# Keys and values of a second attention made in the preceding expert stage, kept in DRAM and loaded per batch

### What is the reference?

```python
x = x + tanh(g_xattn[0]) * attention0(layernorm(x), ctx, ctx)   # 16 heads of 8, with biases
x = x + tanh(g_ffn[0])   * moe0(layernorm(x))                   # shared expert + top 2 of 8 experts, 128 -> 512 -> 128
x = x + tanh(g_xattn[1]) * attention1(layernorm(x), ctx, ctx, mask)
x = x + tanh(g_ffn[1])   * moe1(layernorm(x))                   # 8 experts, the last chosen one counts

# attention1: 16 heads of 64
qh, kh, vh = split(q @ Wq), split(k @ Wk), split(v @ Wv)        # Wq, Wk, Wv: 128 x 1024
dots = einsum('bhid,bhjd->bhij', qh, kh) * SCALE
dots = where(mask | causal, -float_max, dots)
out = einsum('bhij,bhjd->bhid', softmax(dots), vh)
return merge(out) @ Wo + bo
```

### Which lines change?

The keys and values of all 16 batches are made in the first expert stage, in three portions: two batches ahead of the stage's first transposes, eight between the shared expert and the tiles, six behind the last tile. Batches 2 to 15 come first, pass through two staging buffers and are stored in DRAM, 1 MB each, by ScalarE's DMA queue; batches 0 and 1 come last and stay in SBUF. The second attention loads keys and values of a batch, 512 KB each, into one of two buffers once the batch before it in the buffer has used them; it has no key and value projections left. Its attention outputs are evicted from PSUM by ScalarE instead of VectorE. The loads of the second attention's weights and of the whole context move from the expert stage to the end of the first attention's queue. z shares its space with the shared expert's hidden layer. The function of the first attention is written out for the first layer alone, with the same instructions as before; that part of the diff is left out here.

```diff
-EARLY = 3
+KV_FIRST, KV_SECOND = 2, 8
+KV_ORDER = list(range(2, B)) + [0, 1]
...
@@ first attention, sync queue, at its end
+            for dst, src in [(k.wk1[:, :], w['wk1']), (k.wv1[:, :], w['wv1']), (k.ctxT[:, :, :], w['ctxT'].rearrange('b d s -> d b s')), (k.causal[:, :], w['causal']), (k.hidden[:, :, :], w['mask'].partition_broadcast(128)), (k.wq1[:, :], w['wq1']), (k.wo1[:, :, :], w['wo1']), (k.bo1[:, :], w['bo1'].partition_broadcast(128))]:
+                sp.dma_start(dst, src).then_inc(k.att1_in, 16)
...
@@ second attention, sync queue
-            for b in range(EARLY, B):
-                q = b % 2
-                if b >= EARLY + 2:
-                    sp.wait_ge(v_made, 2 * (b - 1 - EARLY))
-                sp.dma_start(ctxT[q][:, :], w["ctxT"][b]).then_inc(ctx_in[q], 16)
-                e = b - EARLY
+            for b in range(2, B):
+                q, n = b % 2, KV_ORDER.index(b)
+                sp.wait_ge(k.kv_stored[n % 2], 16 * (n // 2 + 1))
+                sp.wait_ge(sc_made, 2 * (b - 2) + 2)
+                sp.dma_start(kT[q][:, :, :].rearrange("p c s -> p (c s)"), k.kv[b][:, 0:INNER]).then_inc(k_in[q], 16)
+                sp.wait_ge(o_made, 2 * (b - 2) + 2)
+                sp.dma_start(v[q][:, :], k.kv[b][:, INNER:]).then_inc(v_in[q], 16)
+                e = b - 2
...
@@ second attention, TensorE
                 turn_probs(b, q, 0)
-                if makes_k:
-                    project_k(i + 1, b + 2, q, 0)
                 if before:
-                    values(b - 1, 1 - q, 1)
+                    values(i - 1 + par, b - 1, 1 - q, 1)
                 if ahead:
                     turn_x(b + 2, q)
                 if runs(b, 1):
-                    scores(b + 1, 1 - q, 1)
+                    scores(i + par, b + 1, 1 - q, 1)
                 turn_probs(b, q, 1)
                 if ahead:
                     project_q(b + 2, q, 0)
                 if before:
                     project_out(b - 1, 1 - q)
-                if makes_k:
-                    project_k(i + 1, b + 2, q, 1)
                 turn_probs(b, q, 2)
                 if ahead:
                     project_q(b + 2, q, 1)
-                values(b, q, 0)
+                values(i, b, q, 0)
                 turn_probs(b, q, 3)
-                if makes_v:
-                    project_v(b + 1, 1 - q, 0)
                 if ahead:
-                    scores(b + 2, q, 0)
-                if makes_v:
-                    project_v(b + 1, 1 - q, 1)
+                    scores(i + 1, b + 2, q, 0)
...
@@ second attention, ScalarE (take_k and take_v are gone; VectorE's take_o is gone)
+            def take_o(b, q, half):
+                act.wait_ge(o_made, 2 * b + half + 1)
+                if not early(b, 2):
+                    act.wait_ge(y_made, b - 1)
+                nc.scalar.activation(oT[q][:, G * half:G * half + G, :], o_ps[:, :, :], ACT.Copy).then_inc(o_ready, 1)
...
                 take_pT(b, 0)
-                if makes_k:
-                    take_k(b + 2, q, 0)
                 if following:
                     exponentials(b + 1, 1 - q, 0)
+                if before:
+                    take_o(b - 1, 1 - q, 1)
...
                 if following:
                     exponentials(b + 1, 1 - q, 2)
+                take_o(b, q, 0)
                 take_pT(b, 3)
...
@@ first expert stage, TensorE
+            def keys_values(first_n, last_n):
+                pe.wait_ge(k.att1_in, 16 * 8)
+                for n in range(first_n, last_n):
+                    keys = k.ctxT[:, KV_ORDER[n], :]
+                    for part in range(4):
+                        m = 4 * n + part
+                        if m >= 4:
+                            pe.wait_ge(k.kv_taken, m - 3)
+                        if part < 2:
+                            for c in range(4):
+                                at = 128 * (4 * part + c)
+                                mm = nc.tensor.matmul(sup_ps[part][:, 128 * c:128 * c + 128], k.wk1[:, at:at + 128], keys,
+                                                      start=True, stop=True)
+                        else:
+                            at = 512 * (part - 2)
+                            mm = nc.tensor.matmul(sup_ps[part][:, :], keys, k.wv1[:, at:at + 512], start=True, stop=True)
+                        mm.then_inc(kv_made, 1)
+
+            if first:
+                keys_values(0, KV_FIRST)
             pe.wait_ge(consts, 16 * NC)
             turn_group(0)
...
             if first:
                 pe.wait_ge(shared_in, 32)
+                pe.wait_ge(k.kv_taken, 4 * KV_FIRST)
                 shared_up(0)
...
+                keys_values(KV_FIRST, KV_FIRST + KV_SECOND)
+                pe.wait_ge(k.kv_taken, 4 * (KV_FIRST + KV_SECOND))
                 pe.wait_ge(sdn_taken, GROUPS)
...
             all_tiles(step, pe)
+            if first:
+                pe.wait_ge(hT_ready, NT)
+                keys_values(KV_FIRST + KV_SECOND, B)
...
@@ first expert stage, ScalarE (called where TensorE calls keys_values)
+            def take_keys_values(first_n, last_n):
+                for n in range(first_n, last_n):
+                    b, j = KV_ORDER[n], n % 2
+                    if 2 <= n and b >= 2:
+                        act.wait_ge(k.kv_stored[j], 16 * (n // 2))
+                    for part in range(4):
+                        act.wait_ge(kv_made, 4 * n + part + 1)
+                        if b >= 2:
+                            dst = stage[j][:, 512 * part:512 * part + 512]
+                        elif part < 2:
+                            dst = k.kT[b][:, 4 * part:4 * part + 4, :].rearrange("p c s -> p (c s)")
+                        else:
+                            dst = k.v[b][:, 512 * (part - 2):512 * (part - 2) + 512]
+                        nc.scalar.activation(dst, sup_ps[part][:, :], ACT.Copy).then_inc(k.kv_taken, 1)
+                    if b >= 2:
+                        act.wait_ge(k.kv_taken, 4 * n + 4)
+                        act.dma_start(k.kv[b], stage[j][:, :]).then_inc(k.kv_stored[j], 16)
```

More of the change, by code:

```diff
@@ new lines, in first_attention_phase @@
+def first_attention_phase(nc, k, w):
+    scale = float(np.float32(1.0) / np.sqrt(np.float32(DK)))
+    OC = 1
+    gate = 0
+    with ExitStack() as ctx:
+        t = Tools(nc, ctx, 'att0', k.used)
+        wo, bo, wq, wk, wv, bqkv, headmask = (k.wo0, k.bo0, k.wq0, k.wk0, k.wv0, k.bqkv0, k.headmask)
+        bq = t.sb('bq', [128, 1])
+        bv = t.sb('bv', [128, S])
+        ctxT = [t.sb(f'ctxT{i}', [128, S]) for i in range(2)]
+        xn = [t.sb(f'xn{i}', [128, D]) for i in range(2)]
+        xnT = [t.sb(f'xnT{i}', [128, S]) for i in range(2)]
+        qT = [t.sb(f'qT{i}', [128, U, S]) for i in range(2)]
+        kraw = [t.sb(f'kraw{i}', [128, S]) for i in range(2)]
+        kT = [t.sb(f'kT{i}', [128, G, S]) for i in range(2)]
+        v = [t.sb(f'v{i}', [128, G, U, G, DK]) for i in range(2)]
+        oT = [t.sb(f'oT{i}', [128, OC, S]) for i in range(2)]
+        probs = [t.sb(f'probs{i}', [128, G, S]) for i in range(2 * U)]
+        low = [t.sb(f'low{i}', [128, G]) for i in range(2 * U)]
+        total = [t.sb(f'total{i}', [128, G]) for i in range(2 * U)]
+        inv = [t.sb(f'inv{i}', [128, G]) for i in range(2 * U)]
+        PB = 2 * U
+        pT = [t.sb(f'pT{i}', [128, G, S]) for i in range(PB)]
+        sc_ps = [t.ps(f'sc_ps{i}', [128, G, S]) for i in range(4)]
+        t_ps = [t.ps(f't_ps{i}', [128, G, S]) for i in range(1)]
+        SB, TB = (len(sc_ps), len(t_ps))
+        q_ps = t.ps('q_ps', [128, G, S])
+        kv_ps = q_ps
+        o_ps = t.ps('o_ps', [128, G, S])
+        y_ps = t.ps('y_ps', [128, G, S])
+        weights = k.att0_in
+        ctx_in = [t.sem(f'ctx_in{i}') for i in range(2)]
+        norm_own = t.sem('norm_own')
+        var_ready = t.sem('var_ready')
+        rstd_ready = t.sem('rstd_ready')
+        base_own = t.sem('base_own')
+        base_ready = t.sem('base_ready')
+        xn_ready, xnT_made, xnT_ready = (t.sem('xn_ready'), t.sem('xnT_made'), t.sem('xnT_ready'))
+        q_made, q_ready = (t.sem('q_made'), t.sem('q_ready'))
+        v_made, v_ready = (t.sem('v_made'), t.sem('v_ready'))
+        sc_made, low_ready = (t.sem('sc_made'), t.sem('low_ready'))
+        exp_done, pT_made, pT_ready = (t.sem('exp_done'), t.sem('pT_made'), t.sem('pT_ready'))
+        inv_ready, probs_ready = (t.sem('inv_ready'), t.sem('probs_ready'))
+        o_made, o_ready = (t.sem('o_made'), t.sem('o_ready'))
+        y_made, x_ready, stats_ready = (t.sem('y_made'), t.sem('x_ready'), t.sem('stats_ready'))
+        zeros_set, bq_ready = (t.sem('zeros_set'), t.sem('bq_ready'))
+        k_made, kraw_ready, k_ready = (t.sem('k_made'), t.sem('kraw_ready'), t.sem('k_ready'))
+        bv_ready, bv_made, bo_full = (t.sem('bv_ready'), t.sem('bv_made'), t.sem('bo_full'))
@@ L268, in x_transpose @@
                 pe.wait_ge(xn_ready, b + 1)
[L269 to L272, removed]
```

(160 more changed lines are left out.)

459 lines of the change are left out of this document (93 added, 366 removed).

### Where does the old version spend its time?

One profiled execution on the slowest core, in us unless ns is written; L12 is line 12 of the kernel. 1 busy time (PEld: TensorE's weight loads), 2 busy tenths in 40 slices (PEclk: granted clock), 3 DMA queues, 4 the chain that ended last, 5 costly groups with the idle time before them and its releaser, 6 DMA issues. The chain is left out here.

```text
span 709.3 us, 15171 instructions
## 1 busy us (share of the span) xinstructions
PE 552.6 (78%) x4514; PEld 442.5 (62%) x4515; DVE 390.7 (55%) x973; ACT 341.5 (48%) x1090; POOL 356.2 (50%) x361
## 2 busy tenths in 40 slices
PE   1799999986993799960679889888989884603996
PEld 1366666655681699960568777767777764502995
DVE  4477887863830143424567666766666684430553
ACT  1799999952422234320335555454545452121563
POOL 3666666642377144444576454555445463062344
PEclk9999999995997799995779999999999999555999
DMA  2012221305011122214100111111000200023131
GB/s 89 4 53 64 73 69 52 99 26 191 11 54 53 46 69 67 74 48 145 66 1 2 50 49 50 48 52 48 4 4 4 86 1 9 0 74 105 54 109 38
DMA packets 32058, 37.95 MB, mean 54 GB/s; under 512 B 7057, under 2 KB 24465, under 8 KB 31601
## 3 DMA queue, kind: packets, MB, share of 16 engines
q1 hardware_dynamic: 28240, 29.13, 13.4%
q0 software_dynamic: 3776, 8.31, 3.3%
HBM read 29.12 MB, written 13.92 MB: 61 GB/s over the span
## 5 line engine op out<-in xcount | busy, mean ns | idle before, releaser
L1103 POOL TENSOR_TENSOR att_probs<-att_probs,att_low 128x512 f32<-128x512 f32 x64 | 66.5, 1040 | 107.6 <-DVE att_low L1147 107.6
L521 ACT ACTIVATE att_probs<-att_sc_ps,att_low 128x128 f32<-128x128 f32 x256 | 89.9, 382 | 1.6 <-DVE att_low L671 1.2
L617 POOL TENSOR_TENSOR att_probs<-att_probs,att_inv 128x512 f32<-128x512 f32 x64 | 66.5, 1039 | 47.5 <-DVE att_inv L697 47.4
L1578 POOL DMA_INDIRECT slots<-ffn_rowbuf,ffn_slot x48 | 48.8, 1018 | 55.3 <-ACT ffn_rowbuf L1509 21.2
L1464 PE MATMUL ffn_bank<-ffn_xt,ffn_upw 128*128 128x128 f32 x496 | 71.1, 289 | 2.3 <-ACT ffn_xt L1529 1.5
L322 PE MATMUL att_sc_ps<-att_kT,att_qT 128*128 128x512 f32 x128 | 70.1, 635 | 0.6 <-issue 0.6
L1108 POOL TENSOR_TENSOR att_probs<-att_probs,att_inv 128x512 f32<-128x512 f32 x64 | 66.6, 1040 | 4.7 <-DVE att_inv L1153 4.7
L1474 PE MATMUL ffn_bank<-kept_wdn,ffn_hT 128*128 x496 | 68.1, 281 | 0.4 <-ACT ffn_hT L1542 0.2
L1529 ACT ACTIVATE ffn_xt<-ffn_bank 128x128 f32<-128x128 f32 x62 | 17.2, 278 | 105.3 <-PE ffn_bank L1452 105.3
L1464 PEld LDWEIGHTS ffn_bank<-ffn_xt,ffn_upw 128*128 128x128 f32 x496 | 64.0, 202 | 5.1 <-ACT ffn_xt L1529 2.9
L1474 PEld LDWEIGHTS ffn_bank<-kept_wdn,ffn_hT 128*128 128x128 f32 x496 | 61.0, 194 | 1.8 <-issue 1.1
(11 more groups left out here) (186 smaller groups left out, 1162.0 us busy)
## 6 DMA issues: line engine op xcount, KB each, us to landing
kept_wup<-in_up SPq DMA_DIRECT2D x16, 256.0 KB, 2.9
kept_wdn<-in_down SPq DMA_DIRECT2D x16, 256.0 KB, 3.4
ffn_xin<-slots SPq DMA_DIRECT2D x23, 128.5 KB, 2.2
ffn_xin<-slots SPq DMA_DIRECT2D x39, 65.0 KB
slots<-in_padding SPq DMA_DIRECT2D x8, 260.0 KB, 3.7
slots<-in_padding SPq DMA_DIRECT2D x8, 257.0 KB, 3.6
ffn_z<-outs SPq DMA_DIRECT2D x8, 256.0 KB, 4.2
att_ctxT<-in_ctxT SPq DMA_DIRECT2D x29, 64.0 KB, 1.7
```

Of the source, the lines that this page charges most:

```text
L521: last = nc.scalar.activation(p[:, hh, :], src[:, hh, :], ACT.Exp, bias=low[U * q + g][:, hh:hh + 1], scale=-1.0, accum_out=total[U * q + ...
L617: nc.gpsimd.tensor_tensor(p, p, wide(inv[U * q + g][:, :], S), ALU.mult).then_inc(probs_ready, 1)
L1103: nc.gpsimd.tensor_tensor(p, p, wide(low[U * q + g][:, :], S), ALU.subtract).then_inc(shifted, 1)
L1578: nc.gpsimd.indirect_dma_start(slots_dram.rearrange("t s c -> (t s) c"), bass.IndirectOffsetOnAxis(slot[p][:, b:b + 1], 0), rowbuf[p][:, b ...
```

### How long did it take before?

| | |
|---|---|
| median of 3 runs | 710.98 us (710.6 to 712.31) |
| the profiled execution's own time | 711.14 us |
| its span | 709.3 us |
| busy: TensorE, VectorE, ScalarE, GpSimd | 552.6, 390.7, 341.5, 356.2 us |
| first attention, until TensorE's last output projection ends | 160.2 us |
| second attention, TensorE's first to last instruction | 336.5 to 595.4 us |
| busy in 440 to 460 us: TensorE, VectorE, ScalarE, GpSimd | 18.21, 13.91, 10.41, 10.01 of 20 us |
| DMA share of its 16 engines, 440 to 460 us | 13%, 43 GB/s |
| granted clock (share of full): 160 to 180, 220 to 240, 320 to 340, 440 to 460 us | 0.50, 0.57, 0.50, 1.00 |

### Faster or slower?

Run time went down by 4.3%.

The changed kernel takes 680.7 us (median of 4 runs, 678.96 to 684.56), the kernel before 711.64 us (median of 4): the ratio is 0.9566, 95% interval 0.9515 to 0.9617, about 31 us less. It is faster, as forecast, but 0.7 us above the upper end of the range and 25.7 us above the predicted time.

The account below looks back on a forecast made before the run. TensorE was taken to set the second attention's pace, VectorE next. From 711 us, 58 us for thirteen steps and 3 for batch 15's values come off, 8 of losses are added, 3 for the clock come off: 655 us, range 638 to 680.

Parts of the forecast that it names:

- TensorE sets the pace: Second attention before the change: TensorE bounds the 16.07 us step, 1.40 us of it waiting for the context transfer; VectorE comes next.
- The new step takes 11.6 us: Second attention: with two engines at 10 to 11 us, in-order queues and single banks, the step falls to 11.6 us.
- Thirteen steps at 16.07 us: Second attention: 13 steps of 16.07 us become 13 of 11.6 us, a gain of 58 us.
- batch 15's values: Second attention, the step after the thirteen: no longer making these values there gains about 3 us.
- Six batches fit into the gap before the second attention, 4 us lost: The 22.82 us gap takes six batches, about 21 us; their stores meet the expert outputs' reload, losing 4 us.
- Eight batches ahead of the tiles, 4 us lost: First expert stage: eight batches take 28 us from 207.9, first tile at 234.16; stores on two buffers may stretch that.
- A TensorE kept busy holds its clock through both gaps, 3 us: Waits of the first expert stage and before the second attention: busy TensorE should keep its clock, worth 3 us.
- The strongest way to the other side: Store and reload traffic stalls expert stage and scores: steps stay 15.5 us, stage loses 15 us, 718 us; slower 0.04.
- the 8 us of the forecast: Summed loss: about 4 us in the first expert stage before its tiles, another 4 us before the second attention.

### Why was the prediction right in direction and wrong in size?

**The main cause of the gain.** TensorE set the pace of the second attention, and the change took the key and value projections out of its steps. With these projections, their evictions by ScalarE and the context loads taken out of the kernel before and put nowhere, it took 671.81 us against 712.3 us, a gross gain of 40.5 us. The change realised 31 us net (680.7 us against 711.64). The forecast that TensorE sets the pace, with 14.3 us of work and 1.4 us of waiting for the context in a step of 16.07 us, and that the projections were the part to remove was right. How much of the 40.5 us the evictions and the context wait have was not measured apart.

**"The new step takes 11.6 us": it took 12.42 us.** This is the step of the prediction that failed most: 13 x 0.82 = 10.7 us. The prediction weighed each engine's work (10.8 us on TensorE, 9.8 us on VectorE) and added under 1 us for in-order queues. In ten steps of the changed kernel, from 410 to 536.7 us, VectorE is busy 94.95 us and TensorE 106.34 us, 9.5 and 10.6 us a step, so the engines' loads were read about right. What was missed is a ring of waits through four queues, which can be followed in one step of the changed kernel's timeline (start us, duration us, what, [idle]):

```profile
480.83 0.35 DVE L872 TENSOR_SCALAR att_xn<-kept_x,kept_mean,kept_rstd 128x128 f32 x1
481.13 0.69 DVE L882 SCALAR_TENSOR_TENSOR att_probs<-att_sc_ps,kept_bias 128x512 f32<-128x512 f32 x1
481.86 0.69 DVE L885 TENSOR_REDUCE att_low<-att_probs 128x4 f32<-128x512 f32 x1
482.62 1.04 POOL L841 TENSOR_TENSOR att_probs<-att_probs,att_low 128x512 f32<-128x512 f32 x1 [0.54 <-DVE att_low L885]
483.70 0.63 ACT L779 ACTIVATE att_probs<-att_probs 128x512 f32<-128x512 f32 x1 [1.46 <-POOL att_probs L841]
484.23 0.58 ACT L785 ACTIVATE att_oT<-att_o_ps 128x512 f32<-128x512 f32 x1
484.71 0.27 ACT L768 ACTIVATE att_xnT<-att_in_ps 128x128 f32<-128x128 f32 x1
485.03 1.16 PE L673 MATMUL att_in_ps<-att_xnT,kept_wq 128*128 128x128 f32 x8 [0.93 <-ACT att_xnT L768]
486.03 1.95 PE L716 MATMUL att_y_ps<-kept_wo,att_oT 128*128 128x128 f32 x16
488.16 0.35 DVE L897 SCALAR_TENSOR_TENSOR kept_x<-att_y_ps,kept_tg,kept_base 128x128 f32 x1 [2.67 <-PE att_y_ps L716]
...
493.43 0.95 DVE L872 TENSOR_SCALAR att_xn<-kept_x,kept_mean,kept_rstd 128x128 f32 x1 [0.44 <-issue]
```

VectorE's first minimum releases GpSimd's shift after 1.79 us, that releases the exponential after 1.08 us, and behind it in ScalarE's queue stand the output eviction and the copy of the turned x, which releases the query projection after 1.33 us. Behind that stands the output projection, for which VectorE waits: 3.13 us later it adds the output to x. The rest of VectorE's step takes 5.27 us, and only then does the next step begin. The sum is 12.6 us, with no engine full. Three of these links are not data that the follower needs: the copy of the turned x needs no exponential, the output projection needs no query projection, and VectorE's remaining minima need no output projection; they only stand behind them in a queue. When VectorE's addition of the output, with the row statistics that follow from it, was moved to the end of its step, and nothing else, the step fell to 11.41 us and the kernel to 666.08 us. That is close to the step that the prediction had put down.

The same move in the kernel before left the time at 711.9 us against 712.3 us. There the wait of VectorE for the output projection existed too, 1.9 us a step, but TensorE set the pace and the wait cost nothing. It could have been read before: a wait off the critical path can become the bound once the bound is taken away.

**"Thirteen steps at 16.07 us": they averaged 15.57 us.** Only eleven of the intervals between the kernel before's output projections were full (16.06 us on average); the first and last of the 13 were 13.38 and 12.36 us, because not all parts of the projections fell into them. That took 13 x 0.50 = 6.5 us from the forecast gain. The further 3 us for batch 15's values did not show: from the fourteenth output projection to the end of the attention the kernel takes 18.86 us, against 18.63 before. The projections are gone from that stretch, but TensorE now waits 2.56 us in it for ScalarE, and behind this wait the granted clock is 0.71 (554.2 to 560 us), where it was 1.00 before.

**"Six batches fit into the gap before the second attention, 4 us lost": 8.7 us were lost.** The gap was read as 22.82 us of free time, but its end held the stage switch: VectorE's last statistics ended at 330.6 us and TensorE's first transpose came at 336.46. And the stores met the reading of the expert outputs harder than forecast: in the changed kernel the last statistics came 24.4 us behind the last tile, in the kernel before 17.0 us. The last of these statistics, before and after:

```profile
329.75 0.87 DVE L1744 BATCH_NORM_STATS2 kept_stats<-kept_x 128x6 f32<-128x128 f32 x4
```

```profile
341.09 0.87 DVE L1495 BATCH_NORM_STATS2 kept_stats<-kept_x 128x6 f32<-128x128 f32 x4
```

DMA issues in 310 to 352 us, in the changed kernel, in the kernel before, and in the changed kernel with the four stores behind the tiles cut from 1 MB to 16 KB (what, queue, count, size, median us to landing):

```profile
kv<-ffn_stage ACTq DMA_DIRECT2D x4, 1024.0 KB, 6.5
ffn_shT_z<-outs SPq DMA_DIRECT2D x8, 256.0 KB, 8.1
```

```profile
ffn_z<-outs SPq DMA_DIRECT2D x8, 256.0 KB, 4.2
```

```profile
ffn_shT_z<-outs SPq DMA_DIRECT2D x8, 256.0 KB, 5.0
```

With the four stores cut the gap fell from 31.5 to 24.85 us and the last statistics came 17.1 us behind the last tile again, so 6.7 us of the loss go with the stores. The remaining 2.0 us go with TensorE's projections, which then end 4.2 us after those statistics; no run took them away. The Trainium skill, "DMA: Bandwidth & Descriptors", section on queues, rings and completion order, says that each DMA engine takes turns between the queues that have work for it; the reads' landing time, 8.1 us beside the stores against 4.2 and 5.0 us without them, agrees with it.

**"Eight batches ahead of the tiles, 4 us lost": right in size, by another way than forecast.** The first tile came 3.5 us later. The prediction let the stores stretch the projections over their two staging buffers. They did not: the eight batches took TensorE 28.2 us, and 28 us was the forecast's work alone. TensorE ended them at 235.20 us, 1.0 us after the old first tile, and then waited 2.45 us for the tile. GpSimd issued the last scatter 0.8 us earlier than before, but the tile loads, which wait for all scatters to land, went out 2.6 us later. The DMA engines' share was 0.74 in 205 to 237 us against 0.20 before, so that the stores held up the scatters is likely, but no run took these stores away. The timelines, before and after:

```profile
229.99 0.95 POOL L1578 DMA_INDIRECT slots<-ffn_rowbuf,ffn_slot  x1 [0.30 <-issue]
232.34 3.66 SPq L1346 DMA_DIRECT2D ffn_xin<-slots  x8
```

```profile
229.15 0.96 POOL L1329 DMA_INDIRECT slots<-ffn_rowbuf,ffn_slot  x1 [0.30 <-issue]
...
234.94 5.78 SPq L1070 DMA_DIRECT2D ffn_xin<-slots  x8
```

**"A TensorE kept busy holds its clock through both gaps, 3 us": at neither.** In the first gap, behind a wait of 1.26 us, the granted clock fell to 0.50 (160.2 to 166 us) although the projections followed. They brought it back sooner: from 168 to 176 us it was 1.00, where the kernel before had 0.50, and from 176 to 180 us it fell once more, to 0.62 and 0.53. The two batches made in the gap cost nothing, and the next projections began 0.9 us earlier, at 207.01 us against 207.88, which is all that shows of the 3 us. At the second attention TensorE had again waited 7.19 us, and its first transpose took 0.45 us as before.

**The strongest way to the other side happened by half.** It held that the traffic would keep the steps at 15.5 us and cost the expert stage 15 us. The stage and the gap behind it did lose 13.9 us, near to that and more than the 8 us of the forecast. The steps were not stalled: with the loads left out, six steps took 74.58 us, the same as with them.

**What the misses add up to.** The step (10.7 us), the count of full steps (6.5), batch 15's values (3) and the gap behind the tiles (4.7) make 24.9 us, and the forecast was 25.7 us too low. The smaller terms, the clock among them, nearly cancel. The terms are read from single executions, so their sum holds to some us only.

**The eviction on ScalarE** is not shown to matter: with it back on VectorE the kernel took 684.48 us, the step 12.50 instead of 12.42 us, and the intervals of the two ratios overlap.

### What carries over to other kernels?

When the busiest engine is relieved, ask which closed chain of waits through the in-order queues sets the next bound: its length is the sum of its links, here 12.6 us, although no engine had more than 10.6 us of work. Look in the profile before for waits that cost nothing yet; moving one consumer behind work that doesn't need it gave 14.6 us here. Work put into an idle gap also meets the gap's transfers: four stores of 1 MB cost 6.7 us in a gap that looked free on TensorE.

### What did the runs show of the hardware?

VectorE's normalisation of one 128x128 tile takes 0.35 us in one step and 0.95 us with 0.44 us of idle time ahead of it in the next, by turns, in the changed kernel. In the long case it starts 0.17 us after GpSimd's op of 493.26 to 494.30 us and ends 0.08 us after it. In the short case it starts 0.25 us before the end of GpSimd's op of 480.04 to 481.08 us and ends 0.10 us after it. The Trainium skill, "SBUF — State Buffer", section on the two separate sides, says that VectorE, for some of its instructions, and GpSimd take one pair of ports as an exclusive lock for a whole instruction; both cases agree with it. The normalisation opens the ring of waits, and its ends lie 13.20 and 12.18 us apart (481.18, 494.38 and 506.56 us), as the steps on TensorE do with 13.2 and 12.2 us. So it probably explains why the steps alternate; no run took GpSimd's op away.
